# A graph-layer kernel in which TensorE multiplies constants while it waits for a choice of neighbours

## The chip, the core and the metric

The kernel runs on one core of a Trainium2 chip. The time is the device time of one launch in microseconds; the median of three runs of the kernel before is 1516.85 us (1510.24 to 1518.31). The five engines of the core run side by side and meet only at semaphores: TensorE (PE, with its weight loads as PEld), VectorE (DVE), ScalarE (ACT), GpSimd (POOL) and SyncE (SP), which issues the DMAs.

## The reference

`x` has 64 samples of 128 rows by 512 columns, `adj` is 128 by 128. Four layers follow each other, each added to its input and normalised over the 512 columns:

```
x = layernorm(x + L0(x, adj, b0))     # graph layer with chosen neighbours
x = layernorm(x + L1(x, W_lang, W_grav, W_V, W_O, gate, log_sigma))
x = layernorm(x + L2(x, adj, b2))     # as L0, with its own choice
x = layernorm(x + L3(x, adj*adj, b3)) # product with adj*adj
# L0 and L2, xn = x seen as 512 nodes of 64*128 features:
mean_sim = similarity of the unit vectors of the nodes / 64      # 512 x 512
A        = the 153 largest of each row of mean_sim without the diagonal, else 0
deg      = A.sum(axis=0);  dinv = rsqrt(deg) where deg > 0
An       = dinv[:, None] * A * dinv[None, :]
out      = An^T applied to (xn * adj) + bias
```

So L0 and L2 each need all of the similarity, then the choice, then the column sums of the choice, before their first product with An can start.

## The kernel before, in words

The nodes lie in four groups of 128 (`CH` = 4), on the 128 partitions. Matrix products in which precision matters are split into a high and a low part in fp32r (`_hi`, `_lo`), three products for one. Three programs run one after the other, each with its instructions in a fixed order on every engine, written out by hand; what is ahead in that order goes first, and semaphores hold an engine until its operand is there.

1. `first_similarity` (to about 140 us): norms and similarity of the input (L227, L236).
2. `adjacency` with weights, then `gnn_layer_pair`: the choice for L0, and L0 and L1 for 16 groups of four samples. While these run, ScalarE, GpSimd and TensorE also sum up the similarity for L2.
3. `adjacency` without weights, then `last_layers`: the choice for L2, and L2 and L3.

`adjacency` is where the change lies. VectorE finds the 153 largest of rows 0 to 2 of the node groups in rounds of eight (`max`, L556; `match_replace`, L559), while ScalarE and GpSimd find the 153rd value of the last group by halving (L800, L863). Then VectorE keeps the chosen values of a group in `sim` (L583, L614 for the last) and counts up `chosen`, 1 to 4.

TensorE meanwhile multiplies the 64 samples with `adj`: `early_xw` (L691) in the first `adjacency`, with the twelve jobs on the weights between them, `late_xw` (L746) in the second. ScalarE copies each result out of its bank and counts up `xw_out`; the weight jobs go through two further banks, `prep`, and count up `out`. After these products TensorE has only two short pieces of work left, and each waits for VectorE:

- for each group c, once `chosen` is c + 1: four products that sum the columns of `sim` (L759). The chosen values are the weights, one column of ones moves through: four fp32 products, which the trace shows as eight records of 128x1. After the last, `summed` is counted up.
- VectorE and ScalarE make `dinv` from the sums (L656 to L661), five short instructions. Then four products with the identity (L765, eight records of 128x128) spread `dinv` over the partitions of bank `h`, and `spread` is counted up.

After that VectorE scales `sim` to An (L668), ScalarE takes the high part (L770) and VectorE the low part (L672). The next stage's first products wait for these: L1200 (`l0` in `gnn_layer_pair`) or L2015 (in `last_layers`), 12 products of 512 columns for a sample, three for each of the four groups of An as it becomes ready.

The constants `res_w_hi` (128 by 128, fp32r) and `ones_r` (128 by 128, fp32r) are made in the first program and stay.

Of the kernel before, what the change touches and what calls it, by code (L numbers as in the profile page):

```python
# [14 lines left out]
P = 128  # L15
N = 512
CH = N // P
# [14 lines left out]
HALF = P // 2  # L32
RING = 32
SQ = 6
AN, U, WOV, AFTER_WEIGHTS = 0, 8, 18, 26
AFTER_RING = AFTER_WEIGHTS + RING
STAGE, PARTS, NORMED, SPARE, WORK, EXTRA, SLOTS = 64, 72, 76, 80, 84, 89, 97
# [423 lines left out]
def adjacency(nc, s, sb, sem, banks, weights, later, early):  # L461


    nb = s.nb
# [17 lines left out]
    xw_ps, prep = banks[:4], banks[4:6]  # L482
# [16 lines left out]
    if weights is not None:  # L499
# [4 lines left out]
        w_loaded, made, out, w_hi, w_lo = (sem(x) for x in ("w_loaded", "made", "out", "w_hi_ready", "w_lo_ready"))  # L504
# [3 lines left out]
        xw_made, xw_out = sem("xw_made"), sem("xw_out")  # L508
        xw_stored = [sem(f"xw_stored{k}") for k in range(8)]
        jobs = [("turn", None, c) for c in range(CH)]  # L510
# [4 lines left out]
    else:  # L515
        x_at = s.place("x_at", PARTS, (4, N))
        x, xres = later
        x_there, xw_made, xw_out = [sem(f"x_there{k}") for k in range(4)], sem("xw_made"), sem("xw_out")
# [157 lines left out]
    def tensor(pe):  # L676
        def add_turned(out, c, j):
            nc.tensor.matmul(out, hl_sb[:, j, c * P:(c + 1) * P], s.ident[:], start=False, stop=False,  # L678
                             skip_group_check=True)

        def add_plain(out, row):
            return nc.tensor.matmul(out, s.ident[:], row, start=False, stop=True, skip_group_check=True)

        def early_xw(n):
            b = order[n]
            if n >= RING:
                pe.wait_ge(x_back[n % 4], 16 * ((n - RING) // 4 + 1))
            if n >= 4:
                pe.wait_ge(xw_out, n - 3)
            for c in range(CH):  # L690
                mm = nc.tensor.matmul(xw_ps[n % 4][:, c * P:(c + 1) * P], xr[:, b % RING, c * P:(c + 1) * P],  # L691
                                      s.adj[:], start=True, stop=True)
            mm.then_inc(xw_made, 1)

        def prepare(n):
            kind, _, c = jobs[n]
            bank = prep[n % 2]
            if n == 0:
                pe.wait_ge(w_loaded, 16 * len(w_dram))
            if n >= 2:  # L700
                pe.wait_ge(out, n - 1)
            if kind == "turn":
                for j in range(CH):
                    mm = nc.tensor.transpose(bank[:, j * P:(j + 1) * P], raw["o"][:, j, c * P:(c + 1) * P], s.ident[:])
            elif kind == "ov":
                for j in range(CH):
                    mm = nc.tensor.matmul(bank[:], raw["v"][:, j, c * P:(c + 1) * P], wo_t[:, j, :],
                                          start=(j == 0), stop=(j == CH - 1))
            else:
                for j in range(CH):  # L710
                    mm = nc.tensor.matmul(bank[:, 0:N - c * P], raw[kind][:, j, c * P:(c + 1) * P],
                                          raw[kind][:, j, c * P:N], start=(j == 0), stop=(j == CH - 1))
            mm.then_inc(made, 1)

        pe.wait_ge(act_hl, 2)
        pe.wait_ge(dve_hl, 2)
        for j in range(CH):
            mm = nc.tensor.transpose(g[:, j * P:(j + 1) * P], hl_sb[:, j, 0:P], s.ident[:])
        mm.then_inc(t0_made, 1)
        for j in range(1, CH):  # L720
            add_turned(at.hh[1][:, (j - 1) * P:j * P], 1, j)
        add_plain(at.hh[1][:, 0:P], hl_sb[:, 1, P:2 * P])
        add_turned(at.hh[3], 3, 3)
        add_plain(at.hh[3], hl_sb[:, 3, 3 * P:N]).then_inc(raised, 1)
        for j in range(2, CH):
            add_turned(at.hh[2][:, (j - 2) * P:(j - 1) * P], 2, j)
        add_plain(at.hh[2], hl_sb[:, 2, 2 * P:N]).then_inc(raised, 1)
        for c in range(1, CH):
            pe.wait_ge(row0, 1)
            if c > 1:  # L730
                pe.wait_ge(upper, c - 1)
            for j in range(c):
                mm = nc.tensor.transpose(turned[c][0][:, j * P:(j + 1) * P], sim[:, j, c * P:(c + 1) * P], s.ident[:])
            mm.then_inc(low_made, 1)
        pe.wait_ge(assembled, 1)
        pe.wait_ge(parted, 1)
        if weights is not None:
            for n in range(nb):
                early_xw(n)
                if n in after:  # L740
                    prepare(after[n])
        else:
            def late_xw(q, k):
                pe.wait_ge(x_there[k], 16 * (q + 1))
                for c in range(CH):
                    mm = nc.tensor.matmul(xw_ps[k][:, c * P:(c + 1) * P], x_at[:, k, c * P:(c + 1) * P],  # L746
                                          s.adj[:], start=True, stop=True)
                mm.then_inc(xw_made, 1)

            for k in range(4):  # L750
                late_xw(0, k)
            with pe.Fori(0, nb // 4 - 1) as q:
                for k in range(4):
                    pe.wait_ge(xw_out, 4 * q + k + 1)
                    late_xw(q + 1, k)
        for c in range(CH):
            pe.wait_ge(chosen, c + 1)
            for j in range(CH):
                mm = nc.tensor.matmul(g[:, j:j + 1], sim[:, c, j * P:(j + 1) * P], s.ones_r[:, 0:1].bitcast(F32),  # L759
                                      start=(c == 0 and j == 0), stop=(c == CH - 1 and j == CH - 1),  # L760
                                      skip_group_check=True)
        mm.then_inc(summed, 1)
        pe.wait_ge(dve_done, 4)
        for c in range(CH):
            mm = nc.tensor.matmul(h[:, c * P:(c + 1) * P], dinv[:, c:c + 1].broadcast_to([P, P]), s.ident[:],  # L765
                                  start=True, stop=True)
        mm.then_inc(spread, 1)

    def scalar(act):
        copy = lambda o, i: nc.scalar.activation(o, i, ACT.Copy)  # L770
# [81 lines left out]
    def gpsimd(pool):  # L852
# [73 lines left out]
        near_kth()  # L926

    engines.sync, engines.tensor, engines.scalar, engines.gpsimd, engines.vector = sync, tensor, scalar, gpsimd, vector
    engines.assembled, engines.xw_out, engines.an_hi_ok, engines.an_lo_ok = assembled, xw_out, hi_ready, an_lo_ok
    engines.w_lo = w_lo if weights is not None else None  # L930
# [1224 lines left out]
def adj_resnorm_kernel(nc, x, adj, bias0, w_lang, w_grav, w_v, w_o, gate, log_sigma, bias2, bias3, out):  # L2155
# [7 lines left out]
    with ExitStack() as ctx:  # L2163
# [58 lines left out]
        with ExitStack() as stage_room:  # L2222
            sb, _, sem = scope(nc, stage_room)
            adj_1 = adjacency(nc, s, sb, sem, banks, weights, None, (xr, x, xw_dram, first_loads))
            middle = gnn_layer_pair(nc, s, sb, sem, banks, adj_1, x, xw_dram, x_loaded, xw_in, between,
                                    dst["lang"], dst["grav"], dst["ov"])
            adj_1.following = middle
            program(stage_room, adj_1, middle)
        room_for_an(EXTRA)
        with ExitStack() as stage_room:  # L2230
            sb, _, sem = scope(nc, stage_room)
            adj_2 = adjacency(nc, s, sb, sem, banks, None, (between, s.xres), None)
            adj_2.following = last_layers(nc, s, sb, sem, banks, adj_2, between, s.xres, bias3, out)
            program(stage_room, adj_2, adj_2.following)
# [24 lines left out]
```

## Time and profile before

| | |
|---|---|
| median of the runs (lowest, highest) | 1516.85 us (1510.24, 1518.31) |
| profiled execution, first to last instruction (its own time; nothing outside it is recorded) | 1515.6 us |
| TensorE busy | 1433.5 us (95%), 7544 products |
| VectorE busy | 1146.5 us (76%) |
| ScalarE busy | 840.7 us (55%) |
| GpSimd busy | 601.0 us (40%) |
| mean granted clock of TensorE | 0.969 |

TensorE's clock has two levels, 1.2 and 2.4 GHz; the profile gives the granted clock of a stretch as a share of 2.4 GHz, so 1.00 is the upper and 0.50 the lower level, and a number between them is a stretch with both. A product's record includes the time that it needs to drain, so that products which follow each other overlap in the trace: the pace of a stream is the distance between two starts. An fp32 product shows as two records, an fp32r product as one, and each has a weight load beside it in PEld.

### The profile page before, as it was taken

The numbers are of one execution on the slowest core, as the hardware profiler recorded it, in microseconds if no ns is written. First come the engines' busy times: TensorE is split into PE (matmuls) and PEld (weight loads), VectorE is DVE, ScalarE is ACT, GpSimd is POOL, SyncE is SP. The second block draws the span as 40 slices with busy tenths as digits, with TensorE's granted clock in tenths as the row PEclk, the third lists the DMA queues.
The fourth block names the chain that finished last, engine by engine and source line by source line (L and its number), as shares of the span: only waits on it lengthen the run. The fifth ranks groups of instructions, "written<-read, shape, count | busy, mean of one in ns | idle before, by whom it ended". The sixth has DMA issues, their size and how long they took to land. (4 is left out here: it accounts for less than half of the span.)

```text
span 1515.6 us, 26715 instructions
## 1 busy us (share of the span) xinstructions
PE 1433.5 (95%) x7544; PEld 1206.2 (80%) x7544; DVE 1146.5 (76%) x2945; ACT 840.7 (55%) x1553; POOL 601.0 (40%) x934
## 2 busy tenths in 40 slices
PE   6998997899999999999999999998998978999996
PEld 6887885688888888888888888887887876777774
DVE  5986993466777667776677766766895997999997
ACT  5754873244444554455444554545453873777775
POOL 5960351112211223232322323223160334999996
PEclk9999997899999999999999999999999997999998
DMA  9802963212211222222322223126420771444443
GB/s 358 296 14 84 392 236 122 77 36 77 83 35 55 95 92 104 69 83 78 108 98 76 83 76 111 64 98 236 146 77 29 230 221 35 144 140 147 143 144 106
DMA packets 88029, 185.64 MB, mean 122 GB/s; under 512 B 9888, under 2 KB 10016, under 8 KB 86432
## 3 DMA queue, kind: packets, MB, share of 16 engines
q1 hardware_dynamic: 87968, 184.92, 35.6%
q8 instruction: 27, 0.44, 0.1%
q14 instruction: 34, 0.28, 0.1%
HBM read 134.55 MB, written 50.33 MB: 122 GB/s over the span
## 5 line engine op out<-in xcount | busy, mean ns | idle before, releaser
L236 PE MATMUL bank<-xn_lo,xn_hi 128*128 128x512 f32 (+1 forms) x640 | 154.1, 372 | 9.0 <-DVE v_lo L1651 5.4
L1246 PE MATMUL bank<-wov,ht_hi 128*128 128x512 f32 x512 | 161.7, 397 | 0.0
L1651 DVE TENSOR_TENSOR y_lo<-bank,y_hi 128x512 fp32r<-128x512 f32 x128 | 84.1, 686 | 87.8 <-ACT y_hi L1390 87.8
L953 POOL TENSOR_TENSOR rs_a<-ve_a,neghalf 128x1 f32<-128x1 f32 x64 | 40.4, 631 | 267.4 <-DVE nm_a L947 267.4
L214 ACT ACTIVATE xn_hi<-xn 128x512 fp32r<-128x512 f32 x128 | 80.8, 631 | 98.9 <-DVE xn L207 75.9
L1390 ACT ACTIVATE y_hi<-bank 128x512 fp32r<-128x512 f32 x128 | 72.5, 590 | 112.9 <-PE bank L1219 108.5
L1456 ACT ACTIVATE xo<-xo,nb_b,rs_b 128x512 f32<-128x512 f32 x64 | 52.1, 815 | 133.0 <-POOL nb_b L955 133.0
L219 DVE TENSOR_TENSOR xn_lo<-xn,xn_hi 128x512 fp32r<-128x512 f32 x128 | 114.8, 897 | 9.4 <-ACT xn_hi L214 9.2
L1613 POOL TENSOR_TENSOR acc<-acc,sq 128x512 f32<-128x512 f32 x56 | 76.4, 1365 | 102.9 <-DVE k_g L1751 86.6
L227 PEld LDWEIGHTS bank<-xn_hi 128*128 128x128 f32 x512 | 96.9, 194 | 19.6 <-ACT xn_hi L214 1.7
L1219 PE MATMUL bank<-ht_hi,u_lang 128*128 128x512 f32 x320 | 110.7, 395 | 1.2 <-issue 1.1
L1219 PE MATMUL bank<-ht_hi,u_grav 128*128 128x512 f32 x320 | 109.6, 391 | 0.0
L1651 DVE TENSOR_TENSOR v_lo<-bank,v_hi 128x512 fp32r<-128x512 f32 x64 | 44.1, 688 | 86.5 <-ACT v_hi L1390 86.4
L2015 PE MATMUL bank<-an_hi,xw_hi 128*128 128x512 f32 x256 | 105.5, 412 | 4.1 <-ACT an_hi L770 2.9
L236 PEld LDWEIGHTS bank<-xn_lo,xn_hi 128*128 128x128 f32 x640 | 95.7, 194 | 16.7 <-DVE v_lo L1651 5.5
L1200 PE MATMUL bank<-an_hi,xw_hi 128*128 128x512 f32 x256 | 103.4, 404 | 5.3 <-ACT an_hi L770 2.9
L1246 PEld LDWEIGHTS bank<-wov,ht_hi 128*128 128x128 f32 x512 | 91.7, 189 | 16.1
L1200 PE MATMUL bank<-an_lo,xw_hi 128*128 128x512 f32 x256 | 101.7, 397 | 0.0
L1200 PE MATMUL bank<-an_hi,xw_lo 128*128 128x512 f32 x256 | 101.4, 396 | 0.0
L2015 PE MATMUL bank<-an_hi,xw_lo 128*128 128x512 f32 x256 | 101.4, 396 | 0.0
L2015 PE MATMUL bank<-an_lo,xw_hi 128*128 128x512 f32 x256 | 100.7, 393 | 0.0
L1246 PE MATMUL bank<-wov,ht_lo 128*128 128x512 f32 x256 | 100.1, 391 | 0.0
(262 smaller groups left out, 4115.4 us busy)
## 6 DMA issues: line engine op xcount, KB each, us to landing
xw_dram<-stage SPq DMA_DIRECT2D x64, 256.0 KB, 4.6
stage<-xw_dram SPq DMA_DIRECT2D x64, 256.0 KB, 2.8
stage<-in_x SPq DMA_DIRECT2D x64, 256.0 KB, 2.8
between<-xo SPq DMA_DIRECT2D x64, 256.0 KB, 2.0
xres<-between SPq DMA_DIRECT2D x32, 512.0 KB, 5.8
x_at<-between SPq DMA_DIRECT2D x64, 256.0 KB, 2.9
xin<-between SPq DMA_DIRECT2D x64, 256.0 KB, 2.7
out<-xo SPq DMA_DIRECT2D x64, 256.0 KB, 2.0
```

Source lines behind the costliest of these rows:

```text
L214: self.nc.scalar.activation(self.hi[:, i % 4, :], self.xn[:, i % 4, :], ACT.Copy).then_inc(self.hi_ready, 1)
L219: self.nc.vector.tensor_tensor(self.lo[:, i % 4, :], self.xn[:, i % 4, :], self.hi[:, i % 4, :].bitcast(F32), ALU.subtract).then_inc(self. ...
L227: self.nc.tensor.matmul(self.at.hh[c], h[:, c * P:(c + 1) * P], h[:, c * P:N], start=(i == 0 and c < 3), stop=False, skip_group_check=True)
L236: mm = self.nc.tensor.matmul(out, h[:, c * P:(c + 1) * P], l[:, a:b], start=(i == 0 and c != 1), stop=False, skip_group_check=True)
L1200: mm = nc.tensor.matmul(l0_ps[i % 2][:], xwp[a][:, i % 2, c * P:(c + 1) * P], anp[b][:, c, :], start=(c == 0 and n == 0), stop=(c == CH - ...
L1219: mm = nc.tensor.matmul(yp[k][:], u[a][:, at:at + P], ht[b][:, r, :, :].rearrange("p i n -> p (i n)"), start=(r == 0 and n == 0), stop=(r ...
L1246: mm = nc.tensor.matmul(yp[i % 2][:], ht[a][:, c, i, :], wov[b][:, c, :], start=(c == 0 and n == 0), stop=(c == CH - 1 and n == 2))
L1390: copy = lambda o, i: nc.scalar.activation(o, i, ACT.Copy)
L1456: nc.scalar.activation(xo[:, i, :], xo[:, i, :], ACT.Identity, scale=rs_b[:, i:i + 1], bias=nb_b[:, i:i + 1]).then_inc(xo_ok, 1)
L1613: nc.gpsimd.tensor_tensor(acc[:, k % 3, :], acc[:, k % 3, :], sq[:, t % GRP, :], ALU.add).then_inc(added, 1)
L1651: nc.vector.tensor_tensor(lo, full, hi.bitcast(F32), ALU.subtract).then_inc(done, 1)
L2015: mm = nc.tensor.matmul(l2_ps[i % 2][:], xwp[a][:, i % 2, c * P:(c + 1) * P], anp[b][:, c, :], start=(c == 0 and n == 0), stop=(c == CH - ...
```

## The change

A helper in TensorE's part of `adjacency`, `keep_clock(n)`, issues n products of the two constants, 128 columns each, into the first 128 columns of `prep[0]`, which nobody reads any more. It is called in four places. First, behind the last xw product: TensorE waits until ScalarE has copied the last xw result (and, with weights, the last weight job) out, then issues 30 products in the first `adjacency` or 58 in the second. Then 22 ahead of the wait for the last group's choice, 6 between the column sums and the wait for `dinv`, and 14 after the spread. No wait or product of before is taken away or moved among the others.

```diff
+WARM = (30, 58, 22, 6, 14)
...
+        def keep_clock(products):
+
+            for _ in range(products):
+                nc.tensor.matmul(prep[0][:, 0:P], s.res_w_hi[:], s.ones_r[:], start=True, stop=True)
+
+        pe.wait_ge(xw_out, nb)
+        if weights is not None:
+            pe.wait_ge(out, len(jobs))
+        keep_clock(WARM[0] if weights is not None else WARM[1])
         for c in range(CH):
+            if c == CH - 1:
+                keep_clock(WARM[2])
             pe.wait_ge(chosen, c + 1)
             for j in range(CH):
                 mm = nc.tensor.matmul(g[:, j:j + 1], sim[:, c, j * P:(j + 1) * P], s.ones_r[:, 0:1].bitcast(F32),
                                       start=(c == 0 and j == 0), stop=(c == CH - 1 and j == CH - 1),
                                       skip_group_check=True)
         mm.then_inc(summed, 1)
+        keep_clock(WARM[3])
         pe.wait_ge(dve_done, 4)
         for c in range(CH):
             mm = nc.tensor.matmul(h[:, c * P:(c + 1) * P], dinv[:, c:c + 1].broadcast_to([P, P]), s.ident[:],
                                   start=True, stop=True)
         mm.then_inc(spread, 1)
+        keep_clock(WARM[4])
```

## Rows read from the trace of the kernel before

**Rows 1.** The page: busy time of TensorE, and its granted clock in 40 slices.

```profile
PE 1433.5 (95%) x7544; PEld 1206.2 (80%) x7544; DVE 1146.5 (76%) x2945; ACT 840.7 (55%) x1553; POOL 601.0 (40%) x934
...
PEclk9999997899999999999999999999999997999998
```

**Rows 2.** Waits of TensorE: us in total, times, longest us.

```profile
PE bank L759 <- DVE sim L583: 12.5, 2, 7.9
...
PE bank L2026 <- issue: 5.0, 3, 2.7
...
PE bank L1200 <- ACT an_hi L770: 2.9, 1, 2.9
```

**Rows 3.** Stretches, first hand-over: length, busy (instructions) by engine, clock, DMA, GB/s.

```profile
243.90:246.70 2.80, 0.00 (x1) 0.00 (x0) 0.00 (x0) 0.60 (x1) 2.34 (x6) 1.00 0.48 187
...
248.50:256.50 8.00, 7.15 (x32) 6.98 (x32) 7.13 (x15) 2.75 (x4) 0.00 (x0) 0.50 0.58 184
...
262.50:266.80 4.30, 4.30 (x10) 3.26 (x11) 2.28 (x4) 0.63 (x1) 0.00 (x0) 0.50 0.00 0
267.20:270.20 3.00, 3.00 (x14) 2.42 (x14) 2.31 (x6) 0.63 (x1) 0.00 (x0) 1.00 0.16 42
```

**Rows 4.** Stretches of the second hand-over.

```profile
1244.40:1246.80 2.40, 0.00 (x0) 0.00 (x0) 2.40 (x8) 2.39 (x6) 0.95 (x4) 1.00 0.82 315
1246.80:1252.10 5.30, 0.00 (x0) 0.00 (x0) 5.20 (x14) 0.00 (x0) 4.14 (x8) 0.50 0.02 5
...
1266.10:1270.70 4.60, 4.60 (x11) 3.49 (x12) 2.29 (x4) 0.63 (x1) 0.00 (x0) 0.50 0.00 0
```

**Rows 5.** Timeline, first hand-over: start, us, engine, line, operation [idle before <- releaser].

```profile
241.96 1.95 PE L691 MATMUL bank<-adj_sb,xr 128*128 128x128 f32 x16
...
243.94 0.60 ACT L770 ACTIVATE stage<-bank 128x512 f32<-128x512 f32 x1 [0.30 <-PE bank L691]
...
248.56 5.28 PE L759 MATMUL bank<-ones_r,sim 128*128 128x1 f32 x24 [4.66 <-DVE sim L583]
...
250.46 0.68 DVE L583 SCALAR_TENSOR_TENSOR sim<-work,sim 128x512 f32<-128x512 f32 x1
...
254.63 1.87 PE L759 MATMUL bank<-ones_r,sim 128*128 128x1 f32 x8 [0.79 <-DVE sim L614]
...
257.46 2.07 PE L765 MATMUL bank<-ident,dinv 128*128 128x128 f32 x8 [0.97 <-DVE dinv L661]
```

**Rows 6.** Timeline of the second hand-over.

```profile
1244.36 0.60 ACT L770 ACTIVATE xres<-bank 128x512 f32<-128x512 f32 x1 [0.31 <-PE bank L746]
...
1252.17 5.28 PE L759 MATMUL bank<-ones_r,sim 128*128 128x1 f32 x24 [7.85 <-DVE sim L583]
...
1254.07 0.68 DVE L583 SCALAR_TENSOR_TENSOR sim<-work,sim 128x512 f32<-128x512 f32 x1
...
1258.24 1.86 PE L759 MATMUL bank<-ones_r,sim 128*128 128x1 f32 x8 [0.79 <-DVE sim L614]
```

**Rows 7.** Narrow products near 1002 us (timeline), and stretches there and at 148 us.

```profile
1001.56 0.96 PE L1296 MATMUL bank<-part_of,acc 128*128 128x16 f32 x8
...
1001.50:1004.50 3.00, 1.85 (x13) 1.61 (x13) 2.82 (x15) 2.34 (x6) 0.00 (x0) 1.00 0.00 0
1004.50:1006.00 1.50, 1.50 (x6) 1.08 (x5) 1.40 (x4) 0.70 (x2) 0.71 (x1) 0.50 0.04 11
147.80:150.80 3.00, 1.52 (x11) 1.31 (x12) 1.89 (x4) 2.60 (x7) 0.00 (x0) 1.00 1.03 385
```

**Rows 8.** Stretches: cold 128-column products, a cold start, the long stages behind the hand-overs.

```profile
144.40:147.70 3.30, 3.27 (x14) 2.58 (x12) 0.65 (x2) 0.88 (x3) 0.00 (x0) 0.50 1.04 399
...
285.60:291.10 5.50, 5.50 (x13) 4.34 (x14) 0.50 (x2) 0.00 (x0) 0.00 (x0) 0.50 0.33 98
300.00:990.00 690.00, 689.79 (x3589) 586.46 (x3588) 481.44 (x1504) 346.74 (x665) 179.11 (x336) 1.00 0.24 81
1276.00:1490.00 214.00, 212.83 (x885) 161.28 (x884) 196.78 (x467) 157.44 (x235) 198.79 (x237) 1.00 0.44 141
```

## The prediction

> **What bounds the kernel now.** I read the page first, then the waits of TensorE, then its two hand-overs at 244 and 1244 us stretch by stretch, and last their timelines. The page shows TensorE busy for 95% of the span, so that time lost between its products is lost to the kernel, and a clock row that shows 7 and 8 in the seventh and eighth of its 40 slices (227 to 303 us) and 7 in the 34th (1250 to 1288 us) [rows 1]. The waits show why: the four column sums of the chosen neighbours (L759) waited 12.5 us in two long pieces for VectorE's `sim` [rows 2], and the spread of the degrees (L765) another 0.97 us [rows 5]. There the bound is VectorE's list of selections, not TensorE. In the stretches the reader is to see the granted clock: 1.00 until the xw products end, still 1.00 for the 2.8 us after them, then 0.50 (the 1.2 GHz level) through the idle time, the column sums, the spread and the first 4.3 us of the next stage's 512-column products [rows 3]; the second hand-over repeats it, with a fall 2.4 us after the last product [rows 4]. So each hand-over has work at half clock that could run at full clock: 8 column sums that nothing hides, the spread, and some ten 512-column products.
>
> After the hand-overs TensorE is busy for 689.8 of 690 us and 212.8 of 214 us [rows 8], and what stands between (the first layer's normalisation, the turned tiles) starts from the first product of the new stage. A hand-over that ends later or earlier therefore moves everything behind it by the same amount; nothing there was waiting for a clock of its own.
>
> **The change part by part.** Nothing is removed. Added are products of two constants, 128 columns each, ahead of the waits: 30 (first hand-over) or 58 (second) ahead of all column sums, 22 ahead of the last of the four sums, 6 ahead of the spread, 14 behind it; 72 and 100 in all. Two waits are added ahead of the first batch, for ScalarE's last copy (and last weight copy). Queued behind them on TensorE are only the sums; ScalarE's copy ends at 244.54 [rows 5] and at 1244.96 [rows 6], 4 and 7 us before the first `sim`, so the waits themselves cost nothing.
>
> *Price of a product.* The trace has no stream of them. Streams of small products with a new weight load each follow at (1.95 - 0.28)/15 = 0.111 us at full clock (16 xw products, the last taking 0.28) [rows 5], and eight products of only 16 columns take 0.96 us, or 0.10 apart [rows 7]: the load sets the pace, not the columns. At half clock the one-column sums follow at (5.28 - 0.35)/23 = 0.214 us [rows 5]. These are plain fp32, the new products fp32r. Bounds for fp32r: below, its columns alone, a quarter of a 512-column product (L1200 at half clock: 4.3 us over ten, 0.43 each [rows 3]), 0.107 cold and half of that warm; above, the 0.214 of the sums cold and 0.111 warm, since an fp32 product moves its columns at least as long. I take the upper ends, 0.111 and 0.214: these are the rows of products with one load each, and the load is what the batch has.
>
> The Trainium skill ("TensorE: Matmul & The Clock Gate", "LDWEIGHTS (loading the stationary operand)") puts a load at its column count over 1.2 GHz, which gives an estimate of 0.107 us whatever the array's clock; the trace agrees at full clock and not at half, where one-column products stand 0.214 apart. By the page the batches would cost half as much when cold, which is the rival "cheap products" below.
>
> *Does the clock hold?* First hand-over: the 30 products run from 244.62 for 30 x 0.111 = 3.33 us, to 247.95, inside the wait that ends at 248.56 [rows 5]: free. From there to the batch of 22, TensorE has only one-column sums. Groups 0 and 1 start at once; group 2 waits for the selection that ends at 250.46 + 0.68 = 251.14 [rows 5]. So between 247.95 and about 252 there is no wide product for 4 us, and the question is whether one-column sums count as work. Two rows say no. Thirty-two of them, TensorE shown busy for 7.15 of 8.0 us, left the clock at 0.50, where 4.3 us of 512-column products brought it back [rows 3]. And at full clock the stretch from 1001.5 to 1004.5, busy for 1.85 of 3.0 us but 0.96 of that in 16-column products, ended in a fall to 0.50, while one with less busy time (1.52 of 3.0), all in 128-column products, kept 1.00 [rows 7]. The clock fell 2.8 us after the last wide product at 243.9 and 2.4 us after the one at 1244.4; counted from 247.95 that is 250.4 to 250.8, before group 2 starts. In the second hand-over the 58 products run from 1245.02 to 1251.46 and the clock falls at 1253.9 to 1254.3, before group 2 starts at 1254.07 + 0.68 + 0.06 = 1254.81 [rows 6].
>
> *The sum for a lost clock, first hand-over.* Group 2: 251.2 + 8 x 0.214 = 252.9. Batch of 22 at 0.214 = 4.7, to 257.6. The last group started at 254.63 before [rows 5]: late by 3.0. It is as long as before (1.87, half clock in both). Batch of 6: 6 x 0.214 = 1.28 against 0.97 of idle time: +0.3. Spread as before. Batch of 14: 3.0 against the 2.93 us of idle ahead of L1200 [rows 2]: 0 to +0.1, call it nothing. L1200 then starts cold as before; the clock came back after 4.3 to 5.5 us of wide products at three such places [rows 3, 4, 8], so another phase costs or gives some 0.6 us, and the 14 products ahead could give at most the 2.2 us that ten products lose at half clock. I take nothing. Sum +3.3. Second hand-over: 1254.81 + 1.71 + 4.7 = 1261.2 against 1258.24 [rows 6], the same +3.0, and +0.3. Together +6.6 us.
>
> *The profile and the median.* The profiled execution's span is 1515.6 us and the trace shows nothing around it; the median of the runs is 1516.85, 1.25 above, in runs that spread by 8 us. The span becomes 1522.2 and the median 1516.85 + 6.6 = 1523.4. The 172 more products (344 instructions among 26,715) may also cost a stall in fetching; the longest idle piece for which the trace has no cause but TensorE's own issue is 2.7 us [rows 2], so up to that goes on the upper end.
>
> **Rivals.**
>
> *The clock holds (faster).* The one-column sums do count, no idle piece is longer than 1.5 us, and the batches fit. Then the last group and the spread, 1.87 and 2.07 us at half clock, each save 0.8 to 0.9; the first twelve L1200 products, which `an` releases three at a time, end some 1.9 us earlier; 3.55 us per hand-over, 7.1 in all: 1509.7. It decides at 250.5 us: a clock of 1.00 there. For it speaks that TensorE is idle for at most 1.5 us at a stretch; against it the two rows on narrow products above. The Trainium skill's rule in "TensorE: Matmul & The Clock Gate", "HAM oscillation — how this bites in real kernels", is that idle stretches between bursts of matmuls let the clock drop; by that rule, since no long idle stretch is left, the clock holds and the time is that of this rival.
>
> *Cheap products (no change).* The clock falls, but a cold product takes the 0.107 of its columns. The batch of 22 then takes 2.35 us, from 252.9 to 255.25, late by 0.6, and the 6 fit: +1.3 in all, 1518.1. The same class holds the case in which the 22 bring the clock back on their way, as 3.3 us of cold 128-column fp32 products did before 147.7 [rows 8]: 16 cold and 6 warm ones end at 257.0, late by 2.4, but spread, last group and L1200 run warm and give back 3.55: -1.15 each, 1514.5. Against the latter: those products were fp32 and a new one has half the array time.
>
> *A fall already in the first batch (slower).* The 58 begin 0.7 us after the last xw product. If the clock falls at 1247.7, 34 of them are still to come and cost 7.3 instead of 3.8 us: they overrun the wait at 1252.17 by 2.8, the sums queue behind, and group 2 ends at 1260.1, the 22 at 1264.8 instead of 1258.24, and with the +0.3 this hand-over loses 6.9 instead of 3.3: 1527.0. The fall came 2.4 us after the last product in this hand-over, which is nearly there; against it, 24 products will have run by then.
>
> **How the numbers follow.** Lost clock at the price of loads 0.60, clock holds 0.19, cheap products or a returning clock 0.12, fall in the first batch 0.09. The time of the likeliest is 1523.4; its own range, from a fall after group 2 (22 from 252.1: +2.2 each) and from the stall and the phase above, is 1520 to 1527. Both signs have weight, so the range for 8 in 10 reaches from 1510.5, which takes in the cheap cases and a part of the holding one, to 1528. A measurement of this kernel tells 0.5%, 7.6 us, from no change. Slower by more than that needs over 1524.4: about a third of the likeliest case and all of the last, 0.28. Faster needs under 1509.3: somewhat under half of the holding case and a little else, 0.10. Within: 0.62.
>
> **What would show it.** Right: granted clock 1.00 until about 250 and then 0.50 through the batch of 22 (first start near 253, 0.21 apart), the last column sums starting 3 us later after the choice ends than before, L1200 cold for its first 4 to 5 us. Wrong: a clock of 1.00 in the stretch of the sums; products of the batch 0.11 apart; the last sums starting within 0.3 us of VectorE's last `sim`; L1200's products 0.23 apart from the first on.

## The result and the profile after

The changed kernel takes 1523.72 us (median; 1520.62 to 1525.72), against 1516.85 before: a ratio of 1.0044, 95% interval 1.0029 to 1.0058. It is slower by 6.9 us between the medians and by 6.7 us by the ratio. That is within the 0.5% of "no change" and clear of noise all the same. The profiled execution took 1525.72 us, 1.7 us more than its span.

The page after, busy time and the granted clock in 40 slices:

```profile
span 1524.0 us, 27060 instructions
PE 1455.1 (95%) x7716; PEld 1228.3 (81%) x7716; DVE 1147.7 (75%) x2945; ACT 842.4 (55%) x1553; POOL 602.5 (40%) x934
...
PEclk9999998899999999999999999999999997999998
```

172 products more, 21.6 us more of busy TensorE, and the seventh and eighth slice (8 and 8, before 7 and 8) and the 34th (7 in both) still below 9 [rows 1]: the clock still falls in both hand-overs. Products at the lower level, 0.50, are called cold here, those at 1.00 warm. The timeline of TensorE in the first one (the new products are L760, the sums L771, the spread L778, the next stage L1214):

```profile
246.51 3.56 PE L760 MATMUL bank<-ones_r,res_w_hi 128*128 128x128 f32 x30 [0.69 <-ACT stage L784]
250.50 4.50 PE L771 MATMUL bank<-ones_r,sim 128*128 128x1 f32 x24 [0.43 <-DVE sim L584]
254.87 4.93 PE L760 MATMUL bank<-ones_r,res_w_hi 128*128 128x128 f32 x22
259.60 1.81 PE L771 MATMUL bank<-ones_r,sim 128*128 128x1 f32 x8
261.27 1.52 PE L760 MATMUL bank<-ones_r,res_w_hi 128*128 128x128 f32 x6
262.59 2.02 PE L778 MATMUL bank<-ident,dinv 128*128 128x128 f32 x8
264.26 2.31 PE L760 MATMUL bank<-ones_r,res_w_hi 128*128 128x128 f32 x14
267.53 0.47 PE L1214 MATMUL bank<-an_hi,xw_hi 128*128 128x512 f32 x1 [0.97 <-DVE an_lo L673]
```

Read it by the distance from the first sum, since the whole hand-over lies 1.9 us later in this execution than in the one before (250.50 against 248.56 [rows 5]), from stages that the change doesn't touch. The last sums come 9.10 us after the first ones, before it was 6.07 [rows 5]: +3.03. The spread comes after 12.09 instead of 8.90: +3.19. For the next stage, the rows of its first and 13th product before, and of the 13th after, are

```profile
262.47 0.76 PE L1200 MATMUL bank<-an_hi,xw_hi 128*128 128x512 f32 x1 [2.93 <-ACT an_hi L770]
267.50 0.40 PE L1200 MATMUL bank<-an_hi,xw_hi 128*128 128x512 f32 x1
272.53 0.40 PE L1214 MATMUL bank<-an_hi,xw_hi 128*128 128x512 f32 x1
```

so the first product comes after 17.03 instead of 13.91 (+3.12), and the 13th after 22.03 instead of 18.94 (+3.09). The row of VectorE's last choice after the change is

```profile
255.83 0.69 DVE L615 TENSOR_TENSOR sim<-sim,signs 128x512 f32<-128x512 f32 x1
```

so it is written by 256.5; nothing but the 22 products, which run until 259.6, stands between it and the sums.

The clock in the same stretches (length, busy and instructions by engine, clock, DMA):

```profile
246.60:251.70 5.10, 4.67 (x40) 4.53 (x41) 2.57 (x7) 0.03 (x1) 1.88 (x7) 1.00 0.54 185
251.80:259.50 7.70, 7.67 (x37) 7.58 (x37) 5.82 (x11) 2.62 (x4) 0.00 (x0) 0.50 0.56 186
259.60:265.40 5.80, 5.80 (x29) 5.80 (x29) 1.42 (x7) 0.20 (x1) 0.00 (x0) 0.50 0.05 19
265.50:268.80 3.30, 2.00 (x14) 1.45 (x13) 3.30 (x6) 2.52 (x4) 0.00 (x0) 1.00 0.01 2
268.90:272.20 3.30, 3.30 (x8) 2.65 (x9) 0.95 (x2) 0.00 (x0) 0.00 (x0) 0.50 0.03 5
...
1249.50:1258.60 9.10, 8.05 (x70) 7.90 (x70) 8.96 (x24) 1.76 (x5) 5.04 (x10) 1.00 0.16 60
1258.80:1272.30 13.50, 13.28 (x64) 13.20 (x63) 5.94 (x16) 0.28 (x2) 0.00 (x0) 0.50 0.00 0
```

It holds through the first batch and falls among the one-column sums, with TensorE busy for 4.67 of the 5.10 us before. It stays at 0.50 for 13.6 us of work almost without a break, batches and all, and comes back only when the spread is through, during the batch of 14. The second hand-over is the same to 0.02 us at the last sums:

```profile
1257.23 2.42 PE L771 MATMUL bank<-ones_r,sim 128*128 128x1 f32 x16 [1.05 <-DVE sim L584]
1259.86 1.86 PE L771 MATMUL bank<-ones_r,sim 128*128 128x1 f32 x8 [0.22 <-DVE sim L584]
1261.59 4.93 PE L760 MATMUL bank<-ones_r,res_w_hi 128*128 128x128 f32 x22
1266.32 1.81 PE L771 MATMUL bank<-ones_r,sim 128*128 128x1 f32 x8
```

Last sums 9.09 us after the first, before 6.07 [rows 6]. The spans add up: of 8.4 us between the two profiled executions, 1.9 lie ahead of the first hand-over, 3.1 between the first sums of the two hand-overs (1006.73 against 1003.61 us), 3.3 from there to the end (266.8 against 263.4).

### The profile page after: what moved, and what is told of

The parts are those of the page before. It is cut to its first block and busy times, and to the rows that moved or that the text cites. A ratio compares the mean times of both kernels' runs of the same rounds, so it can differ in the third digit from the quotient of the medians.

```text
span 1524.0 us, 27060 instructions
## 1 busy us (share of the span) xinstructions
PE 1455.1 (95%) x7716; PEld 1228.3 (81%) x7716; DVE 1147.7 (75%) x2945; ACT 842.4 (55%) x1553; POOL 602.5 (40%) x934
## 5 line engine op out<-in xcount | busy, mean ns | idle before, releaser
L1214 PE MATMUL bank<-an_hi,xw_hi 128*128 128x512 f32 x256 | 103.3, 404 | 3.7 <-DVE xw_lo L1665 2.1
L1214 PE MATMUL bank<-an_lo,xw_hi 128*128 128x512 f32 x256 | 101.5, 396 | 0.0
L1214 PE MATMUL bank<-an_hi,xw_lo 128*128 128x512 f32 x256 | 101.3, 396 | 0.0
```

Of the source, the lines that this page charges most:

```text
L1214: mm = nc.tensor.matmul(l0_ps[i % 2][:], xwp[a][:, i % 2, c * P:(c + 1) * P], anp[b][:, c, :], start=(c == 0 and n == 0), stop=(c == CH - ...
```

## The experiments

They stand in two series, each with the kernel before on the same chip. Ratios are to the kernel before of that series (medians 1516.59 for the first four, 1516.74 for the other three); the changed kernel itself was not timed again in them, so it is compared by its ratio, 1.0044. The theory: the clock is lost among the one-column sums because they are narrow, and the cold batch of 22 then overruns the wait.

**The batch of 22 taken out.**

```diff
-WARM = (30, 58, 22, 6, 14)
+WARM = (30, 58, 0, 6, 14)
```

> The changed kernel with batches of 30/58, 0, 6 and 14: only the 22 products ahead of the last group's sums are gone. Theory A (the clock is lost while TensorE has only one-column sums, and the cold 22 then overrun the wait by 3.0 us in each hand-over): the last sums start within 0.3 us of VectorE's last choice, 6.0 us come back, 1517.5 us. Rival B (the loss is the price of 172 more products and their fetching, spread over all batches): 44 of 172 go, so 1.7 us of 6.9 come back, 1522 us.

Measured: 1518.13 us, ratio 1.0008 (0.9996 to 1.0019). Its timeline of the first hand-over:

```profile
247.67 2.02 PE L771 MATMUL bank<-ones_r,sim 128*128 128x1 f32 x16 [0.41 <-DVE sim L584]
250.30 1.08 PE L771 MATMUL bank<-ones_r,sim 128*128 128x1 f32 x8 [0.61 <-DVE sim L584]
253.73 1.86 PE L771 MATMUL bank<-ones_r,sim 128*128 128x1 f32 x8 [2.36 <-DVE sim L615]
```

The last sums are back at 6.06 us after the first, and with them the loss is gone. The other 128 products cost nothing that can be measured; so the rival, a price for each added product, falls (it expected 1522 us).

**36 instead of 22.**

```diff
-WARM = (30, 58, 22, 6, 14)
+WARM = (30, 58, 36, 6, 14)
```

> The changed kernel with 36 products instead of 22 ahead of the last group's sums. Theory A: all 14 more are cold, at 0.214 us each and with nothing beside them: +3.0 us in each hand-over, 1529.7 us. If a longer cold batch brings the clock back on its way, less: 14 at 0.111 and the spread and the next products warm, 1521 to 1525 us. Rival B (price by number of products, 6.9 us over 172): +1.1 us, 1524.8 us.

Measured: 1527.18 us, ratio 1.0078 (1.0065 to 1.0091). Its batch and the sums around it:

```profile
251.11 1.20 PE L771 MATMUL bank<-ones_r,sim 128*128 128x1 f32 x8 [0.61 <-DVE sim L584]
252.17 7.92 PE L760 MATMUL bank<-ones_r,res_w_hi 128*128 128x128 f32 x36
259.89 1.81 PE L771 MATMUL bank<-ones_r,sim 128*128 128x1 f32 x8
```

36 products in 7.72 us are 0.214 each, all cold, as the theory wants; the last sums come 11.42 us after the first sums at 248.47 (11.58 in the second hand-over), 2.3 to 2.5 later than with 22 and not 3.0. The missing 0.5 to 0.7 is in the third group: here most of it ran before the clock fell, 1.06 us from its start to the batch (1.23 in the second hand-over), where in the changed kernel it took 1.73 (1259.86 to 1261.59). So the slope per product is the cold price, and the moment of the fall moves the sum by some 0.6 us per hand-over.

**Sums of 128 columns.** The sums move 128 columns of ones instead of one; the batches stay.

```diff
-mm = nc.tensor.matmul(g[:, j:j + 1], sim[...], s.ones_r[:, 0:1].bitcast(F32), ...)
+mm = nc.tensor.matmul(g[:, j * P:(j + 1) * P], sim[...], s.ones_r[:].bitcast(F32), ...)
...
-nc.vector.tensor_scalar(deg[:], g[:, 0:CH], ...)       # pos alike
+nc.vector.tensor_scalar(deg[:], g[:, 0:N:P], ...)
```

> The changed kernel, batches as they are, but each of the 16 column-sum products moves 128 columns of ones instead of one (the sums stand in every 128th column of the bank, where VectorE reads them). The pace of these fp32 products should stay the same, 0.111 us a record at full clock, since 128 columns and one column both followed at the pace of the weight loads. Theory A (the clock falls because one-column sums do not count as work): the granted clock stays 1.00 through both hand-overs, the batch of 22 fits, and the gain of the rival 'clock holds' appears: 3.5 us per hand-over below the kernel before, 1509.7 us. Rival C (the clock falls because of the idle pieces between batches, or because products of constants do not count): it falls as before and the time stays 1523.7 us.

Measured: 1512.86 us, ratio 0.9976 (0.9965 to 0.9986): some 10 us below the changed kernel (0.9976 against 1.0044), which differs only in the width of the sums, and 3.6 below the kernel before where 7 were expected. Stretches of the first hand-over:

```profile
249.80:256.80 7.00, 6.48 (x55) 6.28 (x55) 6.86 (x14) 2.75 (x4) 0.00 (x0) 1.00 0.63 216
256.80:262.00 5.20, 3.53 (x31) 3.25 (x29) 3.69 (x11) 2.08 (x4) 0.00 (x0) 1.00 0.33 102
...
263.50:266.30 2.80, 2.80 (x7) 2.22 (x8) 0.92 (x2) 0.00 (x0) 0.00 (x0) 0.50 0.03 6
```

and the next stage's first product:

```profile
262.10 0.47 PE L1214 MATMUL bank<-an_hi,xw_hi 128*128 128x512 f32 x1 [1.42 <-ACT an_hi L784]
```

The clock now stays at 1.00 through all sums, the batch of 22 and the spread. So the narrow sums lost it, and neither the short idle pieces nor the constants did: these are as they were, and TensorE is shown busy for 6.48 of 7.00 us here against 4.67 of 5.10 there. The part of the gain that is missing is in the third row: the clock fell at 263.1, after the 14 products, 1.42 us of idle time and the next stage's first three products (in the second hand-over during its first), and most of the first twelve ran cold.

**The same sums without any batch.**

```diff
-WARM = (30, 58, 22, 6, 14)
+WARM = (0, 0, 0, 0, 0)
```

(with the 128-column sums above)

> The 128-column sums without any of the added batches (all five numbers 0, the added waits stay). Theory A: the clock falls in the first wait as in the kernel before (2.4 to 2.8 us after the last xw product), the first 24 sum records run cold for 5.1 us but as wide work, and the clock comes back by the last group or the spread; from there 0 to 3.5 us per hand-over are gained, depending on whether the idle 0.97 and 2.9 us lose it again: 1510 to 1517 us, I say 1513.5. Rival C (these products do not count): as the kernel before, 1516.9 us.

Measured: 1512.97 us, ratio 0.9977 (0.9963 to 0.9992). Stretches of its first hand-over:

```profile
250.30:254.50 4.20, 4.20 (x20) 4.20 (x21) 4.17 (x9) 2.75 (x4) 0.00 (x0) 0.50 0.93 309
...
256.20:258.00 1.80, 1.16 (x8) 0.97 (x8) 1.48 (x5) 0.21 (x1) 0.00 (x0) 1.00 0.05 17
...
263.40:268.20 4.80, 4.80 (x11) 3.61 (x12) 2.31 (x4) 0.63 (x1) 0.00 (x0) 0.50 0.00 0
```

The sums begin cold, the clock comes back among them for the last group, and it is gone again for the next stage. By the medians, widening 16 products gains as much as widening them and adding 172. This trace doesn't show that gain, though: its execution took 1518.37 us, the longest of the twelve, and its two hand-overs together gain 2.0 us up to the 13th product (18.37 and 17.45 us after the first sums, against 18.94 and 18.89). Four of the twelve runs have the mean granted clock of the kernel before (0.971 to 0.973) and took 1516.3 to 1518.4 us; the other eight have 0.976 to 0.980 and took 1507.1 to 1514.6. Without the batches the gain came in most runs and not in all; what differs in the four is not shown.

**128-column sums and denser batches.** The filler is an fp32 product; the last batch is longer. At 128 columns its records follow at the pace of the fp32r ones, 0.115 us warm; at 512 columns, where the load no longer sets the pace, fp32 records follow every 0.43 us (L708 after: eight between 240.44 and 243.88) and fp32r ones every 0.23, both warm. From these, as an estimate, a record of the filler occupies the array about twice as long.

```diff
-WARM = (30, 58, 22, 6, 14)
+WARM = (15, 29, 11, 3, 12)
...
-nc.tensor.matmul(prep[0][:, 0:P], s.res_w_hi[:], s.ones_r[:], start=True, stop=True)
+nc.tensor.matmul(prep[0][:, 0:P], s.ident[:], s.ones_r[:].bitcast(F32), start=True, stop=True)
```

> The 128-column sums of before, and batches of fp32 products (identity by ones, 128 columns, two records each and full array time per record) in place of the fp32r ones: 15/29, 11, 3 and 12 products, which is 30/58, 22, 6 and 24 records at the same pace; the batch behind the spread is longer. Theory A: with the fp32r batches the clock held through sums and spread and fell only in the 1.4 us of idle time ahead of the next stage's products; with denser and longer work there it holds into them, the twelve products start and stay at 0.23 us, and each hand-over gains some 1.8 us more: 3.7 us per hand-over, 1509.2 us. Rival C (idle pieces alone decide): 0.5 us is still idle there, less than in the stretches that fell, so it expects the same; what would speak against both is a fall all the same, 1512.9 us.

Measured: 1510.85 us, ratio 0.9960 (0.9945 to 0.9975): 5.9 us below the kernel before, the best of these by its median (the changed kernel stands at 1.0044). Its stretches:

```profile
250.50:259.70 9.20, 8.33 (x68) 7.94 (x69) 7.88 (x20) 2.95 (x5) 0.00 (x0) 1.00 0.66 214
259.80:267.00 7.20, 6.62 (x42) 5.49 (x41) 5.66 (x9) 2.99 (x5) 0.00 (x0) 1.00 0.05 15
1244.30:1267.00 22.70, 21.04 (x163) 19.46 (x164) 18.62 (x41) 4.47 (x10) 5.01 (x10) 1.00 0.05 19
```

and the last batch with what follows it:

```profile
259.75 2.84 PE L760 MATMUL bank<-ones_r,ident 128*128 128x128 f32 x24
262.85 0.47 PE L1214 MATMUL bank<-an_hi,xw_hi 128*128 128x512 f32 x1 [0.25 <-DVE an_lo L673]
```

The clock is 1.00 throughout both hand-overs. The next stage starts 12.3 us after the first sums instead of 13.9 and runs warm; its 13th product comes after 15.7 us instead of 18.9 (267.50 against 248.56 in the kernel before), 3.2 us gained twice. I had counted 3.7; a part of the difference that the trace shows is 0.33 us of waiting for `an` between the first three products and the next three, which full clock doesn't shorten.

**One-column sums, dense batches between the groups.**

```diff
-WARM = (30, 58, 22, 6, 14)
+WARM = (15, 29, 7, 3, 12)
+BETWEEN = 4
...
-            if c == CH - 1:
-                keep_clock(WARM[2])
+            if c:
+                keep_clock(WARM[2] if c == CH - 1 else BETWEEN)
```

(with the fp32 filler)

> One-column sums as in the changed kernel, but fp32 batches, and not only ahead of the last group: 15/29, then 4 products (0.9 us) between the first and second group and between the second and third, 7 ahead of the last, 3 and 12. The third group then starts 1 us later than it could and still ends before the last choice. Theory A: what counts is wide work in the 4 us in which TensorE has only one-column sums; the clock holds and the time is that of the 128-column sums with the same batches, 1509.2 us. A rival D, that one-column sums by themselves pull the clock down whatever stands between them: it falls, the 7 run cold and fit (3.0 of 3.1 us), time 1516 to 1519 us.

Measured: 1512.40 us, ratio 0.9974 (0.9959 to 0.9989), in runs from 1505.8 to 1519.1. Its stretches:

```profile
249.20:257.30 8.10, 7.90 (x68) 7.71 (x68) 7.65 (x19) 2.95 (x5) 0.00 (x0) 1.00 0.63 195
257.40:265.00 7.60, 7.02 (x45) 6.04 (x46) 5.24 (x9) 2.52 (x4) 0.00 (x0) 1.00 0.17 62
1236.70:1260.00 23.30, 22.23 (x174) 20.75 (x175) 19.11 (x42) 5.00 (x11) 5.02 (x10) 1.00 0.03 12
```

With wide work among them the one-column sums run at full clock here, so they do not pull it down whatever stands between them. In the profiled execution the 13th product of the next stage comes 15.58 us after the first sums, 0.1 better than above. But that execution is the shortest of the twelve, 1505.83 us, and the median is 3.2 us above what I expected. The mean granted clock was 0.987 in it and 0.978 to 0.986 in the other eleven, so these ran longer at the lower level somewhere; whether in the hand-overs is not recorded, and that stays open.

**Dense batches in the places of the change.**

```diff
-WARM = (30, 58, 22, 6, 14)
+WARM = (15, 29, 11, 3, 7)
```

(with the fp32 filler, one-column sums)

> The changed kernel with fp32 products in the same places and of the same lengths in records (15/29, 11, 3, 7 products). Theory A: the clock is lost as before between the first batch and the 22 records, since only one-column sums stand there, and the last sums start 3 us late; but cold fp32 records are full work (3.3 us of them brought the clock back at 147.7 us in the kernel before), so it returns during the 22 or at the spread, and part of the delay comes back later: +0.5 to +2.5 us per hand-over, 1520 us. If density alone were the cause and not the place, the clock would hold: 1509 to 1511 us.

Measured: 1513.33 us, ratio 0.9975 (0.9963 to 0.9988). My size was wrong by 6.7 us, though the mechanism is there. Its second hand-over:

```profile
1251.80:1256.50 4.70, 4.70 (x23) 4.70 (x23) 1.71 (x3) 0.00 (x0) 0.00 (x0) 0.50 0.00 0
1256.60:1266.00 9.40, 7.51 (x48) 6.40 (x48) 5.87 (x13) 2.73 (x5) 0.00 (x0) 0.96 0.00 0
...
1251.73 5.04 PE L760 MATMUL bank<-ones_r,ident 128*128 128x128 f32 x22
1256.56 1.29 PE L771 MATMUL bank<-ones_r,sim 128*128 128x1 f32 x8
...
1262.90 0.47 PE L2029 MATMUL bank<-an_hi,xw_hi 128*128 128x512 f32 x1 [1.36 <-ACT an_hi L784]
```

The clock falls and the 22 records run cold (4.83 us, 0.22 each), as in the changed kernel, but the clock comes back during the last sums, at 1257.3, and from there sums, spread and the next stage run at 1.00, across 1.36 us of idle time too. What I took for a partial repayment was more than the debt: 2.9 us late at the last sums here, and 0.2 early at the 13th product of the next stage (18.7 us after the first sums against 18.9). The first hand-over gained more, which I had not expected either: there all the one-column sums ahead of the batch ran warm, the clock fell at 253.7, about 1 us into the 22 records, and was back at 257.2; the last sums came 1.4 us late and the 13th product 1.8 us early (17.15 against 18.94). So the clock was not lost in the same place each time, and the step of the theory that has it lost ahead of the batch holds for one hand-over of this run.

## Why the prediction was right

**The bound.** Hand-overs move all that follows: 3.1 us at the first and 3.3 from the second on arrive at the end of the span, out of 3.1 each at the next stage's first product. Right. The stall in fetching, kept for the upper end of the range, didn't show: TensorE's idle time ahead of L2040 (L2026 before) without a cause but its own issue is 5.0 us in three pieces, the longest 2.7, as before [rows 2].

**The waits and the first batch cost nothing.** Right: 30 products take (3.56 - 0.28)/29 = 0.113 us each, and an idle 0.43 us still follows them; taking out the 22 alone brings the time back.

**The clock is lost among the one-column sums.** Right in both hand-overs, and the step that the whole forecast hung on. The moment was placed 2.4 to 2.8 us after the first batch; it was 2.7 in the second hand-over and 1.9 in the first (251.8, the batch ending at 249.9), earlier than forecast but without consequence, since group 2 starts at 253.1. The rows on cold sums [rows 3] and on 16-column products [rows 7] were the right ones to weigh, though the second also holds 1.15 us of idle time and did not decide by itself: what decides is that with sums of 128 columns the clock stays. The rule that idle stretches between bursts let the clock drop ("TensorE: Matmul & The Clock Gate", "HAM oscillation — how this bites in real kernels", the Trainium skill) didn't decide here: the longest idle piece before the fall was 0.69 us in the first and 1.05 us in the second hand-over. Busy time as the trace shows it didn't tell the two cases apart: 4.67 of 5.10 us ahead of the fall, 6.48 of 7.00 where the wider sums kept 1.00.

**The price of a cold product.** Right: 4.73 us for 22 is 0.215, against 0.214. The Trainium skill's load time of columns over 1.2 GHz ("TensorE: Matmul & The Clock Gate", "LDWEIGHTS (loading the stationary operand)") gives an estimate of 0.107 us and the time of the rival "cheap products"; the measurement decides for twice that at half clock.

**The sum.** Last sums +3.0, measured +3.03 and +3.02. Batch of 6: +0.3 predicted, +0.16 measured, because the 1.87 us of the last sums' record end in 0.16 us of draining, beside which the batch already runs (8 x 0.214 + 6 x 0.214 = 2.99 is what stands between the starts of the last sums and of the spread); this term missed by half. Batch of 14: nothing predicted, -0.07 measured. Next stage: no gain taken, and none is seen at its 13th product (22.0 us after the first sums against 18.9, still +3.1). But the reason differs from the one I gave: it did not start cold. The clock came back at 265.4 for 3.4 us, during the batch of 14, held through 0.97 us of idle time and the first three products, and fell again at 268.9, after 0.33 us more of waiting; the eight products from 268.8 on ran cold instead of the first ten. I had said the next stage (L1200 before, L1214 after) would be cold for its first 4 to 5 us; that sign was wrong, and that the term still came out at nothing is luck. Together +6.2 by the profile's hand-overs, +6.6 predicted, +6.7 measured by the ratio; the 0.5 between is within the spread of the runs, and its place is not shown.

**The rivals.** "The clock holds" didn't happen here, but its time can be had: its 1509.7 us is nearly what the 128-column sums with dense batches take (1510.85). "A returning clock" is what happens with fp32 products in the same places, 1513.3 against the 1514.5 worked out for it. "A fall in the first batch" didn't happen: the clock is at 1.00 from 1249.5 to 1258.6, through the whole batch of 58.

## What to carry to other kernels

A stretch of one-column products can show as a busy TensorE and lose the clock all the same (4.67 of 5.10 us here); before filling a wait, look at the granted clock beside the narrow work that is left. Where the load sets the pace, try widening the narrow product itself: at full clock 16 records of 128 columns took 2.13 us, 16 of one column 2.02. A filler stands in order ahead of real work, so size it by its price at half clock, or it costs most when it fails.

## What was not expected

In these traces the kind of filler decides more than the number. At the same pace, 22 cold fp32r products in 4.7 us left the clock at 0.50, and so did 36 of them in 7.7 us; after 22 cold fp32 records in 4.8 us it was back 0.7 us later. The same shows behind the spread: 14 fp32r products, 1.42 us of idle time and three 512-column products ended in a fall (128-column sums, first hand-over), where 14 fp32 records, 1.36 us and the same products did not (the last experiment, second hand-over). The two kernels of this second pair also differ in their sums and in what came before, and each has one profiled execution; no run changes the filler of that batch alone.
